# Slot sums of a mixture of experts moved to VectorE, and part of the residual added by transfers

**Trace summary.** The page is one execution under the profiler, slowest core; times in us unless marked ns, Lnnn a source line. Parts: engine busy times, 40 slices in busy tenths (PEclk is TensorE's granted clock), DMA queues, the critical chain, the costliest instruction groups (busy, mean ns, idle before and its releaser), DMA issues.

```text
span 345.7 us, 4753 instructions
## 1 busy us (share of the span) xinstructions
PE 299.8 (87%) x1413; PEld 236.0 (68%) x1414; DVE 253.4 (73%) x498; ACT 153.3 (44%) x236; POOL 225.5 (65%) x223
## 2 busy tenths in 40 slices
PE   0798999797999999999999999999999999799000
PEld 0334444345888888888888888888888888588000
DVE  2879899859589597795995959959687010189992
ACT  1891864224644635628247273463652323172220
POOL 3500399948767777777777777777777724257363
PEclk9999999998999999999999999999999999999755
DMA  7894000043656557656475666656465698587132
GB/s 236 279 392 191 1 0 1 8 131 89 177 175 207 159 172 232 215 146 205 144 254 141 211 171 203 208 195 186 153 211 171 216 361 302 194 280 238 43 121 91
DMA packets 31723, 61.46 MB, mean 178 GB/s; under 512 B 4620, under 2 KB 22029, under 8 KB 31568
## 3 DMA queue, kind: packets, MB, share of 16 engines
q10 hardware_dynamic: 6848, 21.26, 19.8%
q1 hardware_dynamic: 17360, 21.24, 18.1%
q0 software_dynamic: 7488, 18.63, 17.3%
HBM read 48.52 MB, written 14.42 MB: 182 GB/s over the span
## 4 chain that ended last, share of the span: by engine, by line
PE 68%; DVE 12%; POOL 9%; DMA 6%; issue 3%; POOLq 0%; ACT 0%; ACTq 0%; DVEq 0%
PE ps L545 60%; POOL ohB L334 8%; DVE arena L983 5%; PE ps L650 5%; DMA rows<-y_rows 3%; PE ps L555 2%; DMA wrou<-wrouT_in 1%; DVE arena L998 1%; POOL arena L352 1%; DMA arena<-xn_rows,tok_idx 1%; DVE arena L758 1%; DVE rows L733 1%; DMA y_rows<-arena,e_idx 1%; DVE vT L767 1%; DVE rows L814 0%
## 5 line engine op out<-in xcount | busy, mean ns | idle before, releaser
L545 PE MATMUL ps<-arena,rows 128*128 128x256 f32 x624 | 142.8, 383 | 2.4 <-issue 2.4
L545 PEld LDWEIGHTS ps<-arena,rows 128*128 128x128 f32 x624 | 116.8, 192 | 17.2 <-issue 3.0
L352 POOL DMA_INDIRECT arena<-xn_rows,tok_idx x78 | 83.5, 1070 | 27.6 <-issue 21.0
L359 POOL DMA_INDIRECT y_rows<-arena,dst_idx x66 | 72.8, 1103 | 22.3 <-issue 19.8
L911 DVE TENSOR_TENSOR arena<-arena,ps 128x512 f32<-128x512 f32 x39 | 26.3, 675 | 65.7 <-PE ps L545 34.1
L545 PE MATMUL ps<-wdn,arena 128*128 x312 | 73.7, 380 | 0.0
L545 PEld LDWEIGHTS ps<-wdn,arena 128*128 128x128 f32 x312 | 59.3, 190 | 8.2 <-issue 0.3
L498 ACT COPY arena<-ps 128x512 f32<-128x512 f32 x39 | 22.8, 584 | 83.4 <-PE ps L545 83.4
L334 POOL TENSOR_SCALAR ohB<-late 128x128 f16<-128x128 f32 x24 | 30.7, 1291 | 24.9 <-DVE late L819 24.9
L545 PE MATMUL ps<-arena 128*128 128x512 f32 x96 | 45.5, 607 | 0.4 <-DVE arena L758 0.4
L493 ACT ACTIVATE arena<-ps 128x512 f32<-128x512 f32 x39 | 23.5, 602 | 27.5 <-PE ps L545 27.3
(11 more groups left out here) (140 smaller groups left out, 332.3 us busy)
## 6 DMA issues: line engine op xcount, KB each, us to landing
rows<-wgu_in ACTq DMA_DIRECT2D x39, 512.0 KB, 3.8
rows<-y_rows SPq DMA_DIRECT2D x3, 2048.0 KB, 11.1
wdn<-wd_in SPq DMA_DIRECT2D x1, 4096.0 KB, 14.4
rT<-x_in SPq DMA_DIRECT2D x4, 512.0 KB, 6.0
xn_rows<-rT SPq DMA_DIRECT2D x4, 512.0 KB, 3.6
kT<-x_in SPq DMA_DIRECT2D x8, 256.0 KB, 3.3
rows<-y_rows SPq DMA_DIRECT2D x8, 256.0 KB, 5.0
out<-arena SPq DMA_DIRECT2D x8, 256.0 KB, 2.1
```

What stands on the lines that cost most here:

```text
L352: pool.indirect_dma_start(out=xg[i % XG][:, j, :], out_offset=None, in_=xn_rows, in_offset=bass.IndirectOffsetOnAxis(ap=tok_idx[:, 2 * i + ...
L359: pool.indirect_dma_start(out=y_rows, in_=ysb[:, par, j, :], in_offset=None, out_offset=bass.IndirectOffsetOnAxis(ap=idx[:, n + j:n + j + ...
L545: ins = nc.tensor.matmul(dst, lhsT(c), rhs(c), start=(c == 0), stop=(c == C - 1))
```

**Starting point.**

- time, median of 3 runs: 350.5 us (346.2 to 353.23)
- profiled execution, its own time: 347.63 us
- its span: 345.7 us
- busy: PE, DVE, ACT, POOL: 87%, 73%, 44%, 65%
- chain that ended last: PE 68%, DVE 12%, POOL 9%, DMA 6%
- slot load of 2 MB (L282), issue to landing: 11.1 us median of 3
- last-slot load of 256 KB (L288), issue to landing: 5.0 us median of 8
- product with S in PSUM (L998), per group: 0.67 us

**Task.**

```python
x = hidden                                     # (4, 512, 256) f32
xn = layernorm(x)
s = rwkv(xn)                                   # r * wkv scan, times Wo
# mixture of experts: 16 experts, the top 4 of each token, coefficients normalised
for e in range(16):
    coeff = sum(where(top_e == e, top_w, 0))
    h = silu(xn @ w_gate[e]) * (xn @ w_up[e])
    moe = moe + coeff[:, None] * (h @ w_down[e])
out = x + s * silu(moe)
```

**Patch.** The first three slots of all eight groups are summed on VectorE alone: slot 0 ahead of the next to last gating product, six groups of slot 1 ahead of the last one, and the rest behind it. The third slot is loaded in four parts, each with its own semaphore. The last two units put each tile's down product in a PSUM bank of its own, and evacuate and scatter it tile by tile. x is copied to the output in memory for groups 0 to 3 early on, and their results are added to it by transfers that GpSimd issues; for groups 4 to 7 VectorE adds x, and a plain store follows. The counts of rows that end a slot are capped at 6, 4 and 2 tiles below the total.

```diff
...
@@ -174,9 +175,10 @@
         ps = ctx.enter_context(nc.psum_tensor("ps", [P, 8, 512], f32))
         B_XT, B_G, B_HT, B_Y, B_R = 0, 1, 5, 6, 7
         XT_BANK, Y_BANK = [B_XT, B_HT], [B_Y, B_R]
+        LAST_Y_BANK = [(Y_BANK[FIRST % 2], B_XT), (Y_BANK[(FIRST - 1) % 2], B_HT)]
         XN_BANK = [(B_XT, B_Y), (B_HT, B_G + 3)]
         S_BANK = [B_G, B_G + 1, B_G + 2, B_G + 3, B_XT, B_HT, B_R, B_Y]
-        FRONT, BACK = range(5), range(5, T // 2)
+        ADDED, SUMMED, QUARTERS = range(4), range(4, T // 2), 4
         logits = ps[:, B_R, 0:T * E].rearrange("p (t e) -> p t e", t=T)
         LG_BANK = [B_G, B_G + 1, B_G, B_G + 2]
         prefix = ps[:, B_Y, 0:(T + 1) * E].rearrange("p (t e) -> p t e", t=T + 1)
...
@@ -266,12 +269,14 @@
                 for n in range(C * b, C * (b + 1)):
                     sp.dma_start(xre[n], out_order(x_in)[:, 2 * n:2 * n + 2, :]).then_inc(xre_in, 16)
 
-            for b in range(BATCH - 1):
-                reload(b)
+            reload(0)
+            halves = lambda a: a.rearrange("b s d -> (b s) d")[0:len(ADDED) * 2 * P]
+            sp.dma_start(halves(out), halves(x_in)).then_inc(x_in_out, 16)
+            reload(1)
+            reload(2)
 
             counts = [sp.value_load(slot_done[0:1, n:n + 1], min_val=1, max_val=32 * (NP // 2 + 1))
                       for n in range(2 * (TOPK - 1))]
-            units = sp.value_load(used[0:1, 1:2], min_val=FIRST - LAG, max_val=NP - LAG) + LAG
             scattered = [sp.value_load(used[0:1, 3 + par:4 + par], min_val=32 * (NEED // 2), max_val=32 * (NP // 2 + 1))
                          for par in range(2)]
             for s in range(TOPK - 1):
@@ -279,17 +284,23 @@
                     reload(BATCH - 1)
                 for par in range(2):
                     sp.wait_ge(y_out[par], counts[2 * s + par])
-                sp.dma_start(y4[:, :, s, :], y_v[:, :, s, :]).then_inc(y_in[s], 16)
-
-            sp.wait_ge(y_psum, units)
+                if s < TOPK - 2:
+                    sp.dma_start(y4[:, :, s, :], y_v[:, :, s, :]).then_inc(y_in[s], 16)
+                else:
+                    for q in range(QUARTERS):
+                        tt = slice(q * TB, (q + 1) * TB)
+                        sp.dma_start(y4[:, tt, s, :], y_v[:, tt, s, :]).then_inc(y_third_in[q], 16)
+
+            sp.wait_ge(last_y_psum, 2 * 2)
             for par in range(2):
                 sp.wait_ge(y_out[par], scattered[par])
             for n in range(T // 2):
                 sp.dma_start(y4[:, 2 * n:2 * n + 2, TOPK - 1, :], y_v[:, 2 * n:2 * n + 2, TOPK - 1, :]).then_inc(y_last_in[n], 16)
-            for n in range(T // 2):
-                sp.wait_ge(res_ready, n + 1)
+            for n in SUMMED:
+                sp.wait_ge(res_ready, n - SUMMED[0] + 1)
                 sp.dma_start(out_v[:, 2 * n:2 * n + 2, :], acc[:, 2 * n:2 * n + 2, :]).then_inc(out_stored, 16)
-            sp.wait_ge(out_stored, 16 * (T // 2))
+            sp.wait_ge(out_stored, 16 * len(SUMMED))
+            sp.wait_ge(out_added, 16 * len(ADDED))
 
         @block.gpsimd
         def _(pool):
...
@@ -379,25 +390,20 @@
             first = pool.value_load(used[0:1, 2:3], min_val=2 * (FIRST - LAG), max_val=2 * (NP - LAG))
             pool.tensor_copy(e_idx[:, :], dst_idx[:, bass.ds(first, 2 * LAG)]).then_inc(ei_ready, 1)
             pool.wait_ge(ei_ready, 1)
-            for n in range(LAG):
+            for n in range(LAG - 2):
                 scatter(low + n, (FIRST - LAG + n) % 2, e_idx, 2 * n)
-
-            def add(n, a, b, ready):
-                pool.tensor_tensor(acc[:, 2 * n:2 * n + 2, :], a, b, ALU.add).then_inc(ready, 1)
-
-            for n in BACK:
-                tt = slice(2 * n, 2 * n + 2)
-                pool.wait_ge(scaled_ready, n - BACK[0] + 1)
-                add(n, y4[:, tt, 0, :], y4[:, tt, 1, :], half_ready)
-            for n in BACK:
-                tt = slice(2 * n, 2 * n + 2)
-                pool.wait_ge(half_ready, n - BACK[0] + 1)
-                pool.wait_ge(scaled_ready, len(BACK) + n - BACK[0] + 1)
-                add(n, acc[:, tt, :], y4[:, tt, 2, :], back_ready)
-            pool.wait_ge(xre_in, 16 * (T // 2))
-            for n in range(T // 2):
+            for n in range(2):
+                for j in range(2):
+                    pool.wait_ge(last_y_ready, 2 * n + j + 1)
+                    column = 2 * (LAG - 2 + n) + j
+                    pool.indirect_dma_start(out=y_rows, in_=ysb[:, (FIRST + n) % 2, j, :], in_offset=None,
+                                            out_offset=bass.IndirectOffsetOnAxis(ap=e_idx[:, column:column + 1], axis=0),
+                                            bounds_check=last_row, oob_is_err=False).then_inc(y_out[(FIRST + n) % 2], 16)
+
+            pool.wait_ge(x_in_out, 16)
+            for n in ADDED:
                 pool.wait_ge(ffn_times_s, n + 1)
-                add(n, acc[:, 2 * n:2 * n + 2, :], xre[n], res_ready)
+                pool.dma_start(out_v[:, 2 * n:2 * n + 2, :], acc[:, 2 * n:2 * n + 2, :], accum_op=ALU.add).then_inc(out_added, 16)
 
         @block.scalar
         def _(act):
@@ -517,21 +523,12 @@
             step(FIRST - 1, blocks)
             optional(act, blocks, lambda i: step(i, blocks))
             silu(low + LAG - 1, (FIRST - 1) % 2)
-            evac_y(low + LAG - 2, FIRST % 2,
-                   act.value_load(used[0:1, 5:6], min_val=32 * (NEED // 2 - 1), max_val=32 * (NP // 2)))
-            evac_y(low + LAG - 1, (FIRST - 1) % 2,
-                   act.value_load(used[0:1, 4:5], min_val=32 * (NEED // 2), max_val=32 * (NP // 2)))
-
-            act.wait_ge(y_in[0], 16)
-            act.wait_ge(y_in[1], 16)
-            for slots in ((0, 1), (2,)):
-                if slots == (2,):
-                    act.wait_ge(y_in[2], 16)
-                for n in BACK:
-                    for t in (2 * n, 2 * n + 1):
-                        for k in slots:
-                            ins = nc.scalar.activation(y4[:, t, k, :], y4[:, t, k, :], ACT.Copy, scale=coef4[:, t, k:k + 1])
-                    ins.then_inc(scaled_ready, 1)
+            for n, (par, column) in enumerate(((FIRST % 2, 5), ((FIRST - 1) % 2, 4))):
+                act.wait_ge(y_out[par], act.value_load(used[0:1, column:column + 1], min_val=32 * (NEED // 2 - 1), max_val=32 * (NP // 2)))
+                for j in range(2):
+                    act.wait_ge(last_y_psum, 2 * n + j + 1)
+                    nc.scalar.copy(ysb[:, par, j, :], ps[:, LAST_Y_BANK[n][j], j * D:(j + 1) * D]).then_inc(last_y_ready, 1)
+
             for n in range(T // 2):
                 act.wait_ge(acc_ready, n + 1)
                 tt = slice(2 * n, 2 * n + 2)
@@ -663,13 +660,21 @@
                                       lambda c: xTg[:, par, c, :])
                     ins.then_inc(done, 1)
 
+            def down_tile(bank, j, par, expert):
+                return product(ps[:, bank, j * D:(j + 1) * D], lambda h: hT[:, par, h, j * P:(j + 1) * P],
+                               lambda h: wdn[:, h, bass.ds(expert, 1), :].rearrange("p a n -> p (a n)"))
+
             def down(i, par, expert):
                 pe.wait_ge(h_ready, i + 1)
                 wait(pe, y_ready, i - 1)
+                down_tile(Y_BANK[par], 0, par, expert)
+                down_tile(Y_BANK[par], 1, par, expert).then_inc(y_psum, 1)
+
+            def down_last(n, i, par, expert):
+                pe.wait_ge(h_ready, i + 1)
+                wait(pe, y_ready, i - 1)
                 for j in range(2):
-                    ins = product(ps[:, Y_BANK[par], j * D:(j + 1) * D], lambda h: hT[:, par, h, j * P:(j + 1) * P],
-                                  lambda h: wdn[:, h, bass.ds(expert, 1), :].rearrange("p a n -> p (a n)"))
-                ins.then_inc(y_psum, 1)
+                    down_tile(LAST_Y_BANK[n][j], j, par, expert).then_inc(last_y_psum, 1)
 
             def expert_of(i):
                 return pe.value_load(unit_expert[0:1, bass.ds(i, 1)], min_val=0, max_val=E - 1)
@@ -691,17 +696,16 @@
             blocks, low = units_used(pe)
             optional(pe, blocks, step)
             gate_up(low + LAG - 1, (FIRST - 1) % 2, 16 * blocks + 16)
-            down(low + LAG - 2, FIRST % 2, expert_of(low + LAG - 2))
-            down(low + LAG - 1, (FIRST - 1) % 2, expert_of(low + LAG - 1))
+            down_last(0, low + LAG - 2, FIRST % 2, expert_of(low + LAG - 2))
+            down_last(1, low + LAG - 1, (FIRST - 1) % 2, expert_of(low + LAG - 1))
 
             pe.wait_ge(wo_in, 16)
             pe.wait_ge(wkv_ready, C * BATCH)
             for n in range(T // 2):
 
-                if S_BANK[n] == Y_BANK[FIRST % 2]:
-                    pe.wait_ge(y_ready, low + LAG - 1)
-                elif S_BANK[n] == Y_BANK[(FIRST - 1) % 2]:
-                    pe.wait_ge(y_ready, low + LAG)
+                for m in range(2):
+                    if S_BANK[n] in LAST_Y_BANK[m]:
```

(60 more changed lines are left out.)

**Predicted.** TensorE bounds the kernel to about 302 us, then expert-output loads and VectorE; the loop ends near 330.5, plus 4.8 gives a span near 335.5, about 10 less. Keeping 9.5 off 350.5 gave 341 us, range 336.5 to 346.5.

**Effect.** The kernel now needs 4.1% less time.

The changed kernel takes 335.79 us (median of 4 runs, 332.8 to 338.46) where the kernel before took 350.55 us in the same comparison: a ratio of 0.959, with a 95% interval of 0.9454 to 0.9727. It is faster, by 14.8 us of median.

What follows compares the result with a forecast made beforehand.

Steps and rivals of the forecast that it cites:

- VectorE is held by GpSimd's adds: Behind the last gating product, 14 weighted sums took 13.06 us, 0.93 each against 0.405 earlier, because GpSimd's SBUF adds held VectorE.
- The sums of slots 0 and 1 fit ahead of the last two gating products: Slot 0's products (4.3 us) fit VectorE's wait of some 5 us; slot 1's twelve sums (4.9 us) end near 302.
- The loop starts 11.9 us behind the last gating product: Last-slot loads, issued at 311.87 us before, may come about 1 us forward, with first rows near 314.
- The loop takes 16.5 us: Last loop: 8 x (0.81 + 0.67) + 4 x 0.67 = 14.5 us plus about 2 us of small waits, ending near 330.5.
- The finish of 4.8 us behind the last arithmetic stays: Kernel's end: the same 4.8 us of store and finish as before follows the loop, giving a span near 335.5 us.
- Nothing changes up to the last gating product, but for about 1 us that slot 1 may cost: Up to about 302 us TensorE sets the pace; slot 1's sums may hold back the last product by about 1 us.
- The adding transfers end ahead of the rest: Kernel's end: adding transfers of groups 0 to 3 are under way by 323 us and land before the span ends.

**Why the prediction was wrong: the right cause, but each term behind the last gating product too long.**

It said 341 us, with 336.5 to 346.5, and faster; measured are 335.79 us, just under that range, at 0.959 of before (0.9454 to 0.9727). The steps that failed are two terms of its sum: it carried the old finish of 4.8 us over to the changed kernel, where the finish takes 2.6, and it put the last loop at 16.5 us, where it takes 13.9.

Some words first. VectorE's last gating product is its last step of the expert layers, the product of the gate and up outputs of the last unit of 256 rows. Each token has four expert outputs, its slots 0 to 3. The loop begins with the first weighted sum of the last slot and ends with the last arithmetic instruction; the finish is what remains of the span behind it. S is the product with Wo, by which each group's result is multiplied.

The main cause of the gain: behind the last gating product the kernel now takes 27.2 us instead of 43.6. About 8 us of that come from summing two slots ahead of the last two gating products: with those sums put back behind, the changed kernel took 341.7 us and its last loop began 8 us later. Another 8 us come from taking GpSimd's adds of x out of the last loop: with GpSimd adding x on SBUF again the changed kernel took 343.53 us, its loop 19.2 us instead of 13.9 and its finish 4.8 instead of 2.6. With VectorE adding x for all groups, and all else as in that run, it took 337.91.

Point by point:

- *VectorE is held by GpSimd's adds.* Right. With GpSimd's adds two weighted sums of the loop take 1.88 us, without them 0.88. The prediction took the 14 sums of 13.06 us as 0.93 us each; in fact one of them lasted 7.79 us, through six adds of GpSimd in a row, and the others 0.41. The Trainium skill says it so ("SBUF — State Buffer", Who interferes with whom): "A DVE instruction with two SBUF inputs contends with a GpSimd instruction that reads SBUF", and the one that comes second waits the other out. The trace of the kernel before agrees that the two collide: the sum that began at 310.33 us ended at 318.12, 0.3 us behind GpSimd's last add. It does not bear out the order: by the listed starts the sum came 0.11 us ahead of the first add (310.44), and yet it was the sum that waited, and for all six adds in a row.
- *The sums of slots 0 and 1 fit ahead of the last two gating products.* Right in effect. Slot 0 took 4.29 us, all of it hidden. Slot 1's twelve sums ended at 308.87, and the last gating product then still waited 0.60 us for TensorE: they held nothing back. In part that is luck: TensorE's last gate and up product took 5.40 us here, at a granted clock of 0.69, where it took 3.82 at 1.00 before. By an estimate from these numbers, at 1.00 it would have been through 1.6 us earlier, and the sums would have held the gating product by 1.0 us, which is the delay that the prediction had allowed for.
- *The loop starts 11.9 us behind the last gating product* (314 against 302.1). Measured 10.74: a miss of 1.2 us: the last-slot loads were issued 8.0 us behind the gating product (9.8 before), where the forecast had about 8.8, and the first sum followed 2.7 us after, not 3.1.
- *The loop takes 16.5 us.* Measured 13.89; this term was mis-sized by 2.6 us. It put a group at 0.81 + 0.67 us and a residual at 0.67, 14.5 in all, and 2 us of waits on top. What counts is the distance from start to start: 0.79 for two sums, 0.60 for the product with S (326.72 to 327.51 to 328.11) and 0.60 for a residual, which make 8 x 1.39 + 4 x 0.60 = 13.5 us. So 1.0 us of the miss lies in the durations, and 1.6 in waits that did not come.
- *The finish of 4.8 us behind the last arithmetic stays.* This step failed outright. It is 2.6 us now. Of the 4.8 us, about 2.3 were GpSimd's drain behind its own last add, which outlasted the last store. The prediction carried the old finish over to a kernel in which GpSimd ends early. With GpSimd adding x again the finish was 4.76 us.
- *Nothing changes up to the last gating product, but for about 1 us that slot 1 may cost.* Wrong in the other direction: from the first gating product to the last it takes 218.1 us instead of 214.1, and 217.2 to 217.8 in three variants of the changed kernel; the kernel before with all slot sums on VectorE took 215.0. Some 1.5 us of that lie at the gating product of unit 31, which now stands behind the rest of the last scan, ran together with that of unit 32, and made TensorE wait: from the gating product of unit 30 to that of unit 37 it is 38.6 to 38.7 us in all four kernels with the new order and 37.1 in both with the old. Most of the remainder is the last gate and up product, which took 5.40 us instead of 3.82 (last section).
- *The adding transfers end ahead of the rest.* Right. GpSimd issued the last at 327.11 to 328.31 us, and each landed 4.5 to 5.4 us after its issue, so the last was in by about 332.5 us, ahead of the last arithmetic (334.10). With VectorE adding x for all groups instead the kernel took 337.91 us, and the stretch behind the last gating product was 2.7 us longer.

The terms behind the last gating product were too long by 1.2 + 2.6 + 2.2 = 6.0 us; the part ahead of it became 3 to 4 us longer, which the forecast did not have. That leaves 12.5 to 13.3 us of the 16.4 us of gain behind the gating product, by the traces, which the interval on the medians (9.6 to 19.1 us) holds, against 9.5 forecast. That the forecast missed by no more than 5.2 us is in part luck, since the two errors offset each other. What remains open is the cause of the 3 to 4 us ahead of the last gating product, since no run undid the new order of the last scan alone.

**What to carry to other kernels.**

Where VectorE and GpSimd both work on SBUF, ask for the longest single instruction and not for the mean of a group: one that lasts as long as a row of adds on the other engine is being held by them, and handing VectorE more work can be faster than sharing it out: with VectorE adding x the kernel took 337.91 us, with GpSimd adding it 343.53. Sums that follow a stage can be placed where their engine waits within it; gathering them on one engine at the same place made no difference in time that could be told from zero here, putting them back from ahead cost 8 us in the trace. And look which engine's drain ends a kernel: here it was GpSimd's, and the finish was 2.2 us shorter once GpSimd ended its work early.

**What the runs showed of the hardware beyond that.**

- GpSimd's drain lasts. It ended about 4.5 us behind its last add on SBUF (340.93 to 345.4 before; 335.54 to 340.0 with GpSimd adding x in the changed kernel), as long behind its last scatter where it added nothing (311.92 to 316.4 with VectorE adding x for all groups), and 6.7 us behind the issue of its last adding transfer (328.31 to 335.0), while VectorE's drain took 0.73 us.
- TensorE waited 2.35 us before the last gate and up product in the kernel before, and 2.39 in the changed one, but then its granted clock differed. The first pair of lines is the product itself, the second the stretch up to the last gating product (columns: stretch, its length, busy time of PE, PEld, DVE, ACT and POOL, clock, DMA share, GB/s), each before and then after:
```profile
298.09 3.82 PE L545 MATMUL ps<-arena,rows 128*128 128x256 f32 x16 [2.35 <-issue]
```
```profile
303.88 5.40 PE L542 MATMUL ps<-arena,rows 128*128 128x256 f32 x16 [2.39 <-DMA rows<-wgu_in]
```
```profile
298.09:302.10 4.01, 4.01 (x17) 3.14 (x18) 0.00 (x0) 0.60 (x1) 1.00 (x2) 1.00 0.13 41
```
```profile
303.88:309.47 5.59, 5.59 (x18) 4.65 (x19) 4.84 (x12) 0.60 (x1) 1.18 (x1) 0.69 0.27 91
```
  A mean of 0.69 means that part of the stretch ran at 1.2 GHz: in slices of half a microsecond the clock was 1.00 through the wait, 0.50 from about 304 to 307 us, and 1.00 from 307.5 on. The sixteen products took 5.40 us instead of 3.82. All four kernels with the changed order of the last scan had 0.69 to 0.71 there, both with the old order 1.00, though TensorE idled 2.4 to 3.0 us ahead of it in all six. The cause was not tried.
- A scatter of GpSimd that was issued while VectorE ran the 16 products of slot 0 took 2.68 to 2.69 us in three of three kernels, where its neighbours took 0.97; with those products moved behind the last gating product the same scatter took 0.98. But it need not be the scatter that loses: four other scatters were issued beside the moved products and took 0.97 each, and there the 16 products took 4.96 us instead of 4.29. In the kernel before with all slot sums on VectorE, one scatter took 2.58 us beside the products and one 3.26 beside the sums, and the last-slot loads were issued 13.6 us behind the last gating product instead of 9.8; VectorE, busy with its sums, shows no wait for them. What decides between the two was not tried.
